# Reordering the expert choice, the diagonal correction, the sines and the tail of a fused sequence-mixing and expert kernel

## The diff under test

- The diagonal correction of `E` took eight VectorE instructions on 128x128 elements per sequence. It now takes four, each on a quadrant diagonal (32 partitions, all heads, 32 columns); GpSimd prepares what is added (`spot`) by one more instruction.
- The choice of experts moves, in VectorE's step, from behind the statistics to behind the gate and ahead of the turn. One splitting of expert weights (`split_low`) moves behind the statistics.
- GpSimd works on distances and spots ahead of the rotation; ScalarE makes the later two quarters of sines and cosines inside step 0 instead of ahead of the pipeline, and other pieces of its step change places.
- The projections of sequence 1 get PSUM banks of their own, and the first scores no longer wait for the turn of sequence 1.
- SyncE loads the third expert between the clearings, not behind them.
- In the tail the choices are cut in two and interleaved with positions and ranks, and the first matmul layer of the first two shared units comes behind the last rank.

```diff
-NSEL, NPOS, EM = 15, 3, 8
+NSEL, NPOS, EM = 15, 3, 4
+        BC1 = ps[:, 6:8, :].rearrange("p b (c t) -> p (b c) t", c=2)
...
# SyncE
-            for q in range(4, NROW // (P * FILL)):
+            for q in range(4, 8):
                 sp.dma_start(xf[q], filler[:, :, :]).then_inc(s_fill, 16)
-            for e in range(2, NE + 1):
+            load_cum(4)
+            load_expert(2)
+            for q in range(8, NROW // (P * FILL)):
+                sp.dma_start(xf[q], filler[:, :, :]).then_inc(s_fill, 16)
+            for e in range(3, NE + 1):
...
# GpSimd
+            def spots(b):
...
+                gp.tensor_tensor(spot[:, b % 2, :, :, :],
+                                 nratio[:, 2 * b:2 * b + 2, :].rearrange("p j (h o) -> p h j o", o=1).broadcast_to([P, H, 2, 32]),
+                                 eye[:, :].rearrange("p (h j i) -> p h j i", h=1, j=1).broadcast_to([P, H, 2, 32]),
+                                 ALU.mult).then_inc(s_spot, 1)
             def step(k):
                 if live(k, 2):
+                    if k > 1:
+                        pool.wait_ge(s_sel, NSEL * (k - 1))
+                    distances(k + 2)
+                    spots(k + 2)
...
                     rotate(k + 2)
...
-                if live(k, 2):
-                    distances(k + 2)
+                if live(k, -2):
+                    route_rows(k - 2)
                 if live(k, -1):
                     low_part(k - 1)
-                if live(k, -2):
-                    route_rows(k - 2)
# ScalarE
-            for q in range(4):
+            def angles(q):
...
+            angles(0)
+            angles(1)
             def step(k):
...
+                if k < 0:
+                    split_high(0)
+                split_high(k + 2)
                 if live(k, 0):
                     add_eps(k)
...
+                if k == 0:
+                    angles(2)
+                    angles(3)
# VectorE
             def diagonal(b):
-                for h in range(H):
-                    for j in range(2):
-                        dve.wait_ge(s_E, 8 * b + 2 * h + j + 1)
-                        e = E[:, h, 2 * j, :]
-                        v.scalar_tensor_tensor(out=e, in0=ident[:, :], scalar=nratio[:, 2 * b + j, h:h + 1], in1=e,
-                                               op0=ALU.mult, op1=ALU.add).then_inc(s_Em, 1)
+                dve.wait_ge(s_E, 8 * b + 8)
+                dve.wait_ge(s_spot, b + 1)
+                for q in range(4):
+                    r = slice(32 * q, 32 * q + 32)
+                    e = E[r, :, 0::2, r]
+                    v.tensor_tensor(e, e, spot[r, b % 2, :, :, :], ALU.add).then_inc(s_Em, 1)
             def step(k):
...
-                if live(k, 0):
-                    split_low(k + 1)
+                    split_low(1)
+                if live(k, -2):
+                    choose_first(k - 2)
+                    choose_second(k - 2)
                 if live(k, 2) and k >= 0:
                     turn(k + 2)
...
                     statistics(k - 1)
+                if live(k, 0) and k > 0:
+                    split_low(k + 1)
                 if live(k, -2):
-                    choose(k - 2)
+                    positions(k - 2)
                 if live(k, -1):
                     shift_rows(k - 1)
                 if live(k, 1):
                     diagonal(k + 1)
-                if live(k, -2):
-                    positions(k - 2)
...
             table(1)
+            turn(0)
             table(2)
             table(3)
-            turn(0)
+            bias_low()
             steps(step)
# TensorE
             def scores(b):
...
-                pe.wait_ge(s_uv, 2 * min(b + 2, NSEQ))
+                pe.wait_ge(s_uv, 2 * min(b + 2, NSEQ) if b > 0 else 2)
             def step(k):
-                if live(k, 2):
+                if live(k, 2) and k >= 0:
                     project_bc(k + 2)
-                if k < 0:
-                    keep_warm(6, 6)
                 if live(k, 0):
                     values(k)
+                if k < 0:
+                    scores(0)
+                    keep_warm(1, 4)
                 if live(k, 1):
                     project_x(k + 1)
-                if k < 0:
-                    keep_warm(6, 4)
-                scores(k + 1)
                 if live(k, 2):
                     project_z(k + 2)
+                if k >= 0:
+                    scores(k + 1)
+                if live(k, -2):
+                    rank(k - 2)
+                if live(k, 0):
+                    sum_squares(k)
                 if live(k, -2):
...
-                    hold_clock(7, 4)
-                if live(k, 0):
-                    sum_squares(k)
-                if live(k, -2):
-                    rank(k - 2)
+                    hold_clock(7, 6)
...
             sum_squares(NSEQ - 1)
+            hold_clock(0, 4)
+            rank(NSEQ - 3)
+            hold_clock(0, 4)
+            turn_x1(NSEQ - 2)
+            route(NSEQ - 2)
+            hold_clock(0, 6)
+            turn_x1(NSEQ - 1)
+            route(NSEQ - 1)
+            hold_clock(0, 4)
+            rank(NSEQ - 2)
+            hold_clock(0, 8)
+            rank(NSEQ - 1)
...
             first(0, 0)
-            rank(NSEQ - 3)
-            hold_clock(0, 6)
-            turn_x1(NSEQ - 2)
-            route(NSEQ - 2)
-            hold_clock(0, 4)
-            turn_x1(NSEQ - 1)
-            route(NSEQ - 1)
-            rank(NSEQ - 2)
             first(1, 1)
-            rank(NSEQ - 1)
```

More of the change, by code:

```diff
@@ L117, in build @@
         E = sb("E", [P, H, 3, P])
+        eye = sb("eye", [P, 32])
+        spot = sb("spot", [P, 2, H, 2, 32])
         Pm = sb("Pm", [P, H, 3, P])
@@ L250, in build @@
         s_Dm = sem("s_Dm")
-        s_di = sem("s_di")
+        s_eye = sem("s_eye")
+        s_spot = sem("s_spot")
         s_E = sem("s_E")
@@ L454, in expand_dt @@
                                  ALU.mult).then_inc(s_dtx[q], 1)
+            gp.memset(eye[:, :], 0.0).then_inc(s_eye, 1)
+            for q in range(4):
+                pool.wait_ge(s_eye, q + 1)
+                gp.affine_select(out=eye[:, :], in_=eye[:, :], compare_op=ALU.not_equal, fill=1.0,
+                                 base=32 * q, pattern=[[1, 32]], channel_multiplier=-1).then_inc(s_eye, 1)
             pool.wait_ge(s_dt, 1)
@@ L477, in distances @@
                                  channel_multiplier=-1).then_inc(s_Dm, 1)
+            def spots(b):
+                if b == 0:
+                    pool.wait_ge(s_eye, 5)
+                    pool.wait_ge(s_rat, 1)
+                if b > 1:
+                    pool.wait_ge(s_Em, EM * (b - 1))
+                gp.tensor_tensor(spot[:, b % 2, :, :, :],
+                                 nratio[:, 2 * b:2 * b + 2, :].rearrange("p j (h o) -> p h j o", o=1).broadcast_to([P, H, 2, 32]),
+                                 eye[:, :].rearrange("p (h j i) -> p h j i", h=1, j=1).broadcast_to([P, H, 2, 32]),
+                                 ALU.mult).then_inc(s_spot, 1)
             def rms_rows(b):
@@ L534, in send_results @@
                         bounds_check=2 * T - 1, oob_is_err=False).then_inc(s_yk[r % 4], 16)
+            spots(0)
             distances(0)
@@ L572, in _ @@
                 ac.copy(hidT[:, 512 * q:512 * q + 512], ps[:, 2 + q, :]).then_inc(s_hTc[q], 1)
+            act.wait_ge(s_rw, 64)
+            act.wait_ge(s_one, 2)
+            ac.mul(b2p[0:1, :, :], b2a[0:1, :, :], WS).then_inc(s_b2, 1)
             act.wait_ge(s_dtb, 1)
@@ L578, in _ @@
             ac.activation(dta[:, :, :], dta[:, :, :], ACT.Ln, bias=1.0).then_inc(s_abs, 1)
-            act.wait_ge(s_rw, 64)
             for c in range(2):
@@ L586, in _ @@
             ac.activation(spare[:, :], expA[:, 0:1], ACT.Sin, scale=0.0).then_inc(s_A, 1)
+            ac.mul(b2h[32:33, :, :], b2a[32:33, :, :], WS).then_inc(s_b2, 1)
             act.wait_ge(s_Aneg, 2)
-            for q in range(4):
+            def angles(q):
                 w = slice(q * 512, (q + 1) * 512)
@@ L671, in step @@
                     exponentials(k + 1)
+                    if k < 0:
+                        tanh_z(0)
                     keep_x(k + 1)
+                if live(k, 2):
+                    tanh_z(k + 2)
                 if live(k, 0):
                     squares(k)
-                if live(k, 2):
-                    tanh_z(k + 2)
+                if k < 0:
+                    split_high(0)
+                split_high(k + 2)
                 if live(k, 0):
@@ L681, in step @@
                     copy_x1T(k - 1)
-                if live(k, -2):
-                    lay_rows(k - 2)
-                if k < 0:
[L685 to L688, removed]
+                    lay_rows(k - 1)
+                if k == 0:
+                    angles(2)
+                    angles(3)
             def x_high(n, par):
@@ L739, in unit @@
                     spread_weights(n - 8)
-            tanh_z(0)
             steps(step)
```

(48 more changed lines are left out.)

## The program it belongs to

```python
proj = hidden @ W_in                       # z, x, B, C (and dt) side by side
dt = softplus(proj_dt + dt_bias); alpha = exp(-dt * exp(A_log))
theta = cumsum(dt)[..., None] * inv_freq
B, C = rope(B, theta), rope(C, theta)
# h = alpha*h + 0.5*dt*alpha * (Bprev x xprev) + 0.5*dt * (B x x);  y = C . h
y = rms_norm(y * silu(z)) * norm_weight
x1 = layernorm(hidden + y @ W_out)
logits = x1 @ router_w + router_b
sel_w, sel_idx = top_k(softmax(logits), 2) # weights normed to a sum of 1
out = shared(x1) + sum over the two experts of sel_w * expert(x1)   # gelu between w1 and w2
return layernorm(x1 + out)
```

## Baseline

| what | before |
|---|---|
| time, median of 3 runs | 298.0 us (297.18 to 298.78) |
| the profiled execution: time, span | 301.33 us, 299.2 us |
| PE busy (share of the span) | 249.3 us (83%) |
| DVE busy | 213.9 us (71%) |
| ACT busy | 169.4 us (57%) |
| POOL busy | 148.6 us (50%) |
| chain that ended last: PE, DVE, issue, POOL | 48%, 19%, 7%, 5% |
| busy of 15 us at 105 to 120 us: PE, DVE | 12.27 us, 12.38 us |
| busy of 50 us at 200 to 250 us: PE, DVE | 49.85 us, 38.43 us |

### Its profile

One profiled execution on the slowest core, in us unless ns is written; L12 is line 12 of the kernel. 1 busy time (PEld: TensorE's weight loads), 2 busy tenths in 40 slices (PEclk: granted clock), 3 DMA queues, 4 the chain that ended last, 5 costly groups with the idle time before them and its releaser, 6 DMA issues.

```text
span 299.2 us, 6952 instructions
## 1 busy us (share of the span) xinstructions
PE 249.3 (83%) x2193; PEld 202.9 (68%) x2193; DVE 213.9 (71%) x585; ACT 169.4 (57%) x437; POOL 148.6 (50%) x200
## 2 busy tenths in 40 slices
PE   7999677488869597887798582999999999999980
PEld 4686456377657565765566372988888888899980
DVE  1256699473997979897957779777778677778570
ACT  2459481526393435536425942467888888886062
POOL 8134316043567647676373672016566665675080
PEclk9799799956959759795969776899999999999997
DMA  7745999540403030210010111112222222200822
GB/s 227 303 138 180 271 415 400 191 140 16 126 11 97 1 106 2 72 36 29 10 38 0 45 55 47 38 39 76 71 83 58 80 61 83 70 30 4 274 79 69
DMA packets 22165, 30.46 MB, mean 102 GB/s; under 512 B 3088, under 2 KB 17111, under 8 KB 22132
## 3 DMA queue, kind: packets, MB, share of 16 engines
q1 hardware_dynamic: 18928, 25.04, 26.0%
q0 software_dynamic: 2496, 4.27, 4.3%
q10 hardware_dynamic: 708, 0.72, 0.8%
HBM read 15.88 MB, written 15.04 MB: 103 GB/s over the span
## 4 chain that ended last, share of the span: by engine, by line
PE 48%; DVE 19%; issue 7%; POOL 5%; DMA 2%; ACT 1%; SPq 0%; POOLq 0%; ACTq 0%; DVEq 0%
DVE E L950 6%; PE ps L1398 6%; PE ps L1397 5%; PE ps L1230 4%; PE ps L1399 4%; PE ps L1341 4%; PE ps L1342 4%; PE ps L1343 4%; POOL routed_rows L507 3%; PE ps L1263 3%; PE ps L1358 2%; PE ps L1392 2%; PE ps L1291 2%; PE ps L1245 1%; PE ps L1453 1%
## 5 line engine op out<-in xcount | busy, mean ns | idle before, releaser
L531 POOL DMA_INDIRECT routed_results<-cum,idall x46 | 47.9, 1040 | 45.7 <-ACT cum L720 36.8
L1398 PE MATMUL ps<-w2p,U 128*128 (+1 forms) x248 | 49.2, 224 | 0.0
L1397 PE MATMUL ps<-w2p,V 128*128 (+1 forms) x248 | 48.8, 224 | 0.0
L1399 PE MATMUL ps<-w2p,U 128*128 (+1 forms) x248 | 48.7, 222 | 0.0
L1003 DVE TENSOR_TENSOR V<-dt,U 128x512 f16<-128x512 f32 x62 | 42.9, 693 | 2.1
L1001 DVE CAST U<-dt 128x512 f16<-128x512 f32 x62 | 28.4, 458 | 18.7 <-PE ps L1399 18.1
L507 POOL DMA_INDIRECT routed_rows<-rows,posu x32 | 32.8, 1025 | 14.4 <-issue 7.3
L712 ACT ACTIVATE dt<-ps,bcur 128x256 f32<-128x256 f32 x92 | 36.3, 486 | 0.0
L465 POOL TENSOR_TENSOR R<-U,V 128x512 f32<-128x512 f32 x8 | 10.2, 1274 | 35.6 <-DVE V L836 30.4
L1398 PEld LDWEIGHTS ps<-w2p,U 128*128 128x128 f16 x248 | 24.6, 99 | 2.8 <-issue 0.2
L1341 PE MATMUL ps<-xh,sc 128*128 128x256 f16 x92 | 25.4, 276 | 0.2 <-ACT dt L712 0.2
(11 more groups left out here) (228 smaller groups left out, 667.0 us busy)
## 6 DMA issues: line engine op xcount, KB each, us to landing
routed_rows<-filler SPq DMA_DIRECT2D x13, 660.0 KB, 11.5
cum<-routed_rows SPq DMA_DIRECT2D x23, 132.0 KB, 2.1
w1r<-in_w SPq DMA_DIRECT2D x9, 256.0 KB, 2.9
w2r<-in_w SPq DMA_DIRECT2D x9, 256.0 KB, 4.3
cum<-cum_rows SPq DMA_DIRECT2D x4, 512.0 KB, 9.5
dt<-cum_rows SPq DMA_DIRECT2D x4, 512.0 KB, 6.0
hid<-in_hidden SPq DMA_DIRECT2D x4, 256.0 KB, 5.5
cosT<-routed_results SPq DMA_DIRECT2D x4, 256.0 KB, 3.9
```

Source lines behind the costliest of these rows:

```text
L531: gp.indirect_dma_start(out=yk, out_offset=bass.IndirectOffsetOnAxis(ap=idall[:, r, s:s + 1], axis=0), in_=yr[:, r % 4, s, :], in_offset=None,
L1397: te.matmul(to, gl[:, par, c0:c0 + P], w2e[:, f, 0, :], start=False, stop=False)
L1398: te.matmul(to, gh[:, par, c0:c0 + P], w2e[:, f, 1, :], start=False, stop=False)
L1399: m = te.matmul(to, gh[:, par, c0:c0 + P], w2e[:, f, 0, :], start=False, stop=(f == FC - 1))
```

## Forecast, written ahead of the run

The prediction took VectorE to bound each pipeline step, idling mainly ahead of the turn. Gains of -26 us and +9 us coming back summed to -17 us, giving 281 us, range 271 to 290.

## Timing with the edit

Run time went down by 6.1%.

| | before | changed |
|---|---|---|
| time, median of 4 runs | 298.39 us (297.18 to 301.23) | 281.3 us (279.46 to 283.97) |
| ratio | | 0.9394, 95% interval 0.9293 to 0.9495 |
| profiled execution: time, span | 301.33 us, 299.2 us | 279.46 us, 277.7 us |
| mean granted clock of TensorE | 0.879 | 0.949 |
| busy: PE, DVE, ACT, POOL | 249.3, 213.9, 169.4, 148.6 us | 238.7, 211.5, 172.4, 159.7 us |

The kernel became 17.1 us faster by the medians. One of its four runs, 283.97 us, was in a slower state and is left out of the ratio, which compares the means of the others: by it the gain is 18.1 us. VectorE has hardly less to do (2.4 us); it does the work with fewer waits.

What follows compares the result with a forecast made beforehand.

Steps and rivals of the forecast that it cites:

- The choice fills the wait, -7 us: VectorE's step: the choice, moved ahead of the turn, fills the wait for projections of B and C, -7 of 10.6 us.
- The quadrant diagonal, -12 us: VectorE's diagonal: four instructions at 1.3 us replace eight at 3.35 us, 2.0 us less in about six steps, -12 us.
- The first weighing 4 us earlier: Start of VectorE's pipeline: first weighing about 4 us earlier than 37.78 us, its scores no longer waiting for the second turn.
- The third expert's load, -3 us: VectorE's wait of 4.67 us for the third expert's weights falls by about 3 us.
- The late sines, +1 us: Step 0: the sines cost table loads beside the exponentials, +1 us.
- TensorE's round becomes the limit, +7 us: Steps: with VectorE freed, TensorE's round limits and GpSimd gains an instruction; 1.2 us back in each of six, +7 us.
- The tail about even, +1 us: Tail: choices close up, first shared units come behind the last rank, TensorE idles 6.16 us there anyway; +1 us.

## Looking back

### Why the prediction was right in its sum and wrong in several steps

It forecast 281 us (271 to 290) for a kernel that went from 298.39 to 281.3 us. The direction and the time came true, but that the sum met the time so closely is luck. The diagonal was to give 12 us and gave about 4 at most; 7 us were to come back on TensorE and did not. These two errors nearly cancel.

**The main cause** is the new order of VectorE's step. The choice of experts, 3.4 us whose input from TensorE is there by then, stands ahead of the turn and fills the wait for the projections of B and C; the split of expert weights no longer stands there. Put alone into the kernel before, this order took it from 299.36 to 292.06 us (ratio 0.9775, interval 0.969 to 0.9859); with the old order put back into the changed kernel the time was 292.46 us, 11.9 us more. In the trace of the order alone two gains show: the split no longer waits for the third expert's weights, which made the time from the second to the third weighing 3.5 us shorter, and the filled waits made the five steps behind it 4.0 us shorter together. (In the last of these, which has no turn, the choice fills a wait of 1.63 us for the products with x.) Between the first and the eighth weighing VectorE then is idle for 10.8 us instead of 21.4. In the changed kernel the idle time ahead of the turn went from 10.6 to 5.1 us, and what is left of it lies in the second and third step.

Point by point:

- **The choice fills the wait, -7 us: the mechanism was right, the size too large.** Of the 10.6 us of idle time, 2.67 lie ahead of the second sequence's turn, before any choice is made, so at most 8.0 could be filled. In the four steps with a choice the wait went from 7.96 to 2.13 us; with the order alone it went to 2.11 us, and these steps got 2.4 us shorter, since the split takes 0.8 us more in its new place. Two more things that the term left out: positions come earlier in the step, so GpSimd's scatters end earlier in the tail (with the old order back, half of the loss, 6.3 us, came behind the last weighing); and in the new place the split no longer makes VectorE wait 4.67 us for the third expert's weights.
- **The quadrant diagonal, -12 us: the mis-sized term.** The prediction took 3.35 us for the old eight instructions in about six steps, and guessed 1.3 us for the new four. The four take 1.76 us in most steps. And the 3.35 us were not the price of the instructions: in the kernel before, the eight took 3.35 us in four of the eight sequences and 2.18 us in three. In the step from 103.87 to 120.82 us five of them took about 0.345 us, and the last three twice as long:

```profile
L950 DVE SCALAR_TENSOR_TENSOR E<-ident,nratio,E x3: 712/722/754, 118.3 to 119.6; 128x128 f32<-128x128 f32 x3
```

  (one line's instructions in a window before: least, median and most ns of one, first and last start). Those three stood beside three GpSimd instructions, and each ended 0.14 to 0.15 us after one of them (GpSimd's timeline before):

```profile
118.12 0.77 POOL L472 TENSOR_SCALAR_AFFINE_SELECT dt<-dt 128x512 f32<-128x512 f32 x1
118.86 0.67 POOL L475 TENSOR_SCALAR_AFFINE_SELECT D<-dt 128x512 f32<-128x512 f32 x1
119.51 0.70 POOL L493 TENSOR_TENSOR x1l<-x1Tb,x1h 128x256 f16<-128x256 f32 x1
```

  The changed kernel has these at other places in GpSimd's step, and there the old eight take 2.19 us. With VectorE's new order alone, and GpSimd's order as before, they still took 23.8 us in all. So of the 1.59 us that a diagonal lost in such a step, 0.43 belong to the quadrants; the other 1.16 went with the GpSimd neighbours, which points to GpSimd's new order, though no run put that back alone. The new diagonal alone in the old kernel gave 298.97 against 299.37 us, nothing; the old one put back into the changed kernel cost about 4 us, with intervals that overlap.
- **The first weighing 4 us earlier: right by the profile, but too much.** The wait of 3.13 us for the first scores is gone, as predicted, and the first weighing began at 33.75 instead of 37.78 us. Two kernels with the start of before weighed first at 35.07 and 35.17 us, so at most about 1.4 us belong to the change, and 2.6 us to the one execution that the prediction read (a kernel with the new start and the old diagonal weighed first at 35.30 us, so even the 1.4 us are not clear): its second turn began 1.1 us later than theirs (29.60 against 28.40 and 28.50 us), and its clock from 30 to 45 us was 0.89 where theirs was 1.00.
- **The third expert's load, -3 us: the wait went, but not by the load alone.** With VectorE's new order alone and the loads as late as before, the wait of 4.67 us was gone too. The load pays for something else: with the loads in the old order the changed kernel took 292.98 us, 12.4 us more, since the later sines were moved behind that very wait on ScalarE. There the second to the third weighing took 23.14 us; with late loads but the sines made early, in the kernel before with VectorE's new order, it took 12.95 us, although ScalarE waited 7.12 us for the weights there too. In the changed kernel the early load is what makes the late sines affordable.
- **The late sines, +1 us: not priced.** They cost two table loads of 1.28 us on ScalarE in step 0; no run moved them back alone.
- **TensorE's round becomes the limit, +7 us: wrong.** In the changed kernel's steps from 83 to 121 us VectorE has no wait at all of those that the profile lists, and is busy 14.13 of 15 us; TensorE is not the limit. What came back came on VectorE itself, by neighbours on GpSimd: in its new place the split takes 1.49 us where it took 0.68. It begins at 101.82 us, beside the second half of GpSimd's rotation, and ends 0.55 us after that half. The two small GpSimd instructions behind it are longer as well (GpSimd's timeline after):

```profile
101.50 1.26 POOL L479 TENSOR_TENSOR R<-V,U 128x512 f32<-128x512 f32 x1
102.73 0.64 POOL L511 TENSOR_TENSOR rstd<-mv,epsl 128x2 f32<-128x2 f32 x1
103.44 1.05 POOL L513 TENSOR_TENSOR rstd<-rstd,half 128x2 f32<-128x2 f32 x1
```

  The small ones took 0.20 and 0.72 us in steps of before. The Trainium skill says, in "SBUF — State Buffer", section "Who interferes with whom", that a VectorE instruction with two inputs in SBUF contends with a GpSimd instruction that reads SBUF, and that the port they share is an exclusive lock. The trace agrees that such pairs slow down: both the split and the old diagonal read two SBUF tensors, and both show it next to GpSimd (1.49 against 0.68 us, 0.712 to 0.754 against 0.345).
- **The tail about even, +1 us: wrong.** From the eighth weighing to the first routed rows it went from 34.9 to 31.3 us; the old tail put back into the changed kernel made that stretch 35.4 us. The late first layer of the shared units cost nothing, because TensorE still waits 5.89 us for the scattered rows (6.16 before).
- **The clock was not in the sum at all.** Its mean in a step went from 0.81 to 1.00, and without the six filler matmuls a step the changed kernel took 287.28 us, at 0.77. So part of the gain rests on the filler, which the kernel before had too, with four matmuls; what the two more are worth no run shows.

The parts don't add up: undone one at a time, order, loads, diagonal and tail cost 11.9, 12.4, 4.4 and 4.4 us, 33 us together, where all of them gave 18. Late loads cost 12.4 us with the late sines behind them, and the shorter diagonal paid nothing where VectorE waits later in the step. The filled wait acts without a higher clock: with the order alone two steps became 1.0 us shorter each, and their turns waited 0.28 and 0.38 us instead of 1.94 and 2.14, while the projections took 3.75 us in both (2.98 and 3.75 before). How much the clock of 1.00 adds in the changed kernel stays open, and so does the worth of GpSimd's new order, the new start and the late sines, which no run undid alone.

### What to carry to other kernels

Ahead of a wait that comes back in every step, look for work in the same stream whose inputs are long there, and put it in front of the wait. A shorter instruction on an engine that waits later in the same step may only lengthen that wait, as the new diagonal alone did here. Before a group's time is taken as its price, look at the least and the median of one instruction, step by step: here what exceeded them stood beside a neighbour's work, and was gone where that work stood elsewhere. Where two moves lean on each other (late sines behind an early load), undo them one at a time, and don't add up what each costs.

### What the runs showed of the hardware

Four VectorE instructions on 32 partitions and 256 elements each took 1.76 us together, not much less than eight on 128 partitions and 128 elements (2.19 us; the free sizes add up to 1,024 elements in both). The instructions of the tile `E` in one step after (least, median and most ns; first and last start):

```profile
L984 DVE TENSOR_TENSOR E<-E,spot x4: 414/416/421, 104.6 to 105.9; 32x256 f32<-32x256 f32 x4
```

Their starts are 0.45 us apart (1.76 us less the last one's 0.42, over three), not less than the 0.416 us that one takes: none begins before the one ahead of it has ended. The old eight, put back, overlapped: 0.27 us each on the whole (2.19 over 8), where one takes 0.35. The Trainium skill, in "VectorE: DVE Perf Modes", section "Two Vector instructions with no wait between them", says that an instruction whose operands start in another group of 32 partitions than those of the one before is held until all earlier ones have finished; the trace agrees, each of the four standing in another group.
